# Last edge stage of a graph kernel: rows added on TensorE, a fifth written by ScalarE, the larger taken by VectorE

## The edit

TensorE copies the gathered left rows into a bank by a product with the identity and adds the right rows to it in the same way. ScalarE writes a fifth of the sum into a tile of its own. VectorE takes the larger of the bank and that tile in one pass, in place of an add and a multiply-and-max. ScalarE's new pass stands at the head of its block. GpSimd's wait for a free buffer is on TensorE's sum now, beside the wait on ScalarE's scaled rows as before.

```diff
--- before.py
+++ after.py
@@ -274,6 +274,7 @@
         c.xl = [tile() for _ in range(GATHERED)]
         c.xr = [tile() for _ in range(GATHERED)]
         c.z = tile()
+        c.ease = tile2()
         c.pv = tile2()
         c.row = [tile(P, LANES * GROW) for _ in range(2)]
         c.own_l, c.own_r = tile2(), tile2()
@@ -287,6 +288,8 @@
         c.fixs = sb("c_fixs", [P, 4, H1])
         c.fixo = sb("c_fixo", [P, GROW])
         c.self_scored = sem("c_self_scored")
+        c.summed = sem("c_summed")
+        c.eased = sem("c_eased")
         c.feats = sem("c_feats")
         c.softened = sem("c_softened")
         c.exps = sem("c_exps")
@@ -609,7 +612,7 @@
                         eng.wait_ge(c.src_in[k], slot(back(s, 2), 16 * LANES))
                         eng.wait_ge(c.dst_in[k], slot(back(s, 2), 16 * LANES))
                     if since(s, GATHERED):
-                        eng.wait_ge(c.feats, total(back(s, GATHERED), 4))
+                        eng.wait_ge(c.summed, total(back(s, GATHERED), 1))
                         eng.wait_ge(c.weighted, total(back(s, GATHERED), LANES * H1))
                     eng.sem_inc(c.go, 1)
                     for tab, col, buf, done in ((xl_d, srcs, c.xl, c.src_in), (xr_d, dsts, c.xr, c.dst_in)):
@@ -1023,17 +1026,15 @@
                 return ap[:, 0:2 * step].rearrange("p (k x) -> p k x", x=step)[:, :, 0:MC].rearrange("p k (h i) -> p k h i", i=HS)[:, :, :, i0:i1]
 
             def edge_scores(g):
-                k, n = parity(g), ring(g, GATHERED)
-                eng.wait_ge(c.src_in[k], slot(g, 16 * LANES))
-                eng.wait_ge(c.dst_in[k], slot(g, 16 * LANES))
+                k = parity(g)
+                eng.wait_ge(c.summed, total(g, 1))
                 if since(g, 1):
-                    eng.wait_ge(c.feats, total(back(g, 1), 4))
-                eng.tensor_tensor(c.z, c.xl[n], c.xr[n], ALU.add).then_inc(c.feats, 1)
-                eng.wait_ge(c.feats, part(g, 4, 1))
-                eng.scalar_tensor_tensor(out=c.z, in0=c.z, scalar=0.2, in1=c.z, op0=ALU.mult, op1=ALU.max).then_inc(c.feats, 1)
-                eng.wait_ge(c.feats, part(g, 4, 2))
+                    eng.wait_ge(c.feats, total(back(g, 1), 3))
+                eng.wait_ge(c.eased, total(g, 1))
+                eng.tensor_tensor(c.z, bank[k][:, :], c.ease[k], ALU.max).then_inc(c.feats, 1)
+                eng.wait_ge(c.feats, part(g, 3, 1))
                 eng.tensor_tensor(lanes(c.z), lanes(c.z), rows[:, 5:6, :].to_broadcast([P, LANES, P]), ALU.mult).then_inc(c.feats, 1)
-                eng.wait_ge(c.feats, part(g, 4, 3))
+                eng.wait_ge(c.feats, part(g, 3, 2))
                 if since(g, 2):
                     eng.wait_ge(c.softened, total(back(g, 2), SOFTC))
                 eng.tensor_reduce(hc(c.soft[k][:, MC:2 * MC])[:, :, 1:HS].rearrange("p h i -> p i h"),
@@ -1041,7 +1042,7 @@
 
             def maxima_c(g):
                 so = c.soft[parity(g)]
-                eng.wait_ge(c.feats, total(g, 4))
+                eng.wait_ge(c.feats, total(g, 3))
                 if since(g, 1):
                     eng.wait_ge(c.softened, total(back(g, 1), SOFTC))
                 if since(g, 2):
@@ -1344,6 +1345,10 @@
                 if active(g):
                     k = parity(g)
                     so = c.soft[k]
+                    eng.wait_ge(c.summed, total(g, 1))
+                    if since(g, 2):
+                        eng.wait_ge(c.feats, part(back(g, 2), 3, 1))
+                    eng.activation(c.ease[k], bank[k][:, :], ACT.Copy, scale=0.2).then_inc(c.eased, 1)
                     eng.wait_ge(c.softened, part(g, SOFTC, 3))
                     if since(g, 2):
                         eng.wait_ge(c.sums, total(back(g, 2), 2 * LANES))
@@ -1538,6 +1543,18 @@
                     turn(y2_bank[parity(g)], b.y2T, b.turned2)
             steps(eng, B_LAGS, b_step)
             wait_node_stores(eng)
+
+            def c_step(s):
+                g = back(s, 1)
+                if active(g):
+                    k, n = parity(g), ring(g, GATHERED)
+                    if since(g, 2):
+                        eng.wait_ge(c.feats, part(back(g, 2), 3, 1))
+                    eng.wait_ge(c.src_in[k], slot(g, 16 * LANES))
+                    eng.matmul(bank[k][:, :], ident[:, :], c.xl[n], start=True, stop=False)
+                    eng.wait_ge(c.dst_in[k], slot(g, 16 * LANES))
+                    eng.matmul(bank[k][:, :], ident[:, :], c.xr[n], start=False, stop=True).then_inc(c.summed, 1)
+            steps(eng, C_LAGS, c_step)
 
             eng.wait_ge(c.fix_dve, 4)
             for h in range(H1):
```

## What the kernel has to compute

```python
xl = (h @ W_l + b_l).reshape(n, H, C)        # H, C = 4, 32
xr = (h @ W_r + b_r).reshape(n, H, C)
feat = leaky_relu(xl[src] + xr[dst], 0.2)
e = einsum('ehc,hc->eh', feat, att)          # a score for each edge and head
m = segment_max(e, dst); p = exp(e - m[dst]); denom = segment_sum(p, dst)
out = segment_sum((p / denom[dst])[:, :, None] * xl[src], dst)
```

## Where the time went without the edit

| | before |
|---|---|
| measured, median of 3 | 3732.95 us |
| profiled execution, its time | 3739.1 us |
| its span | 3737.3 us |
| VectorE busy over the span | 3009.0 us (81%) |
| GpSimd busy over the span | 2691.0 us (72%) |
| ScalarE busy over the span | 2080.1 us (56%) |
| TensorE busy over the span | 2082.8 us (56%) |
| VectorE busy, 2900 to 3000 us (stage c) | 83.98 of 100 us |
| GpSimd busy, the same | 76.84 of 100 us |
| ScalarE busy, the same | 37.20 of 100 us |
| TensorE busy and granted clock, the same | 0.00 of 100 us, 0.50 |

### Its profile

How to read it: one execution, slowest core, us unless ns; L and a number is a source line. 1 busy time by engine, 2 the same in 40 slices (tenths; PEclk the granted TensorE clock), 3 DMA queues, 4 the chain that set the end, 5 groups by cost and what they waited for, 6 DMA issues and landing times. The chain is left out here.

```text
span 3737.3 us, 60778 instructions
## 1 busy us (share of the span) xinstructions
PE 2082.8 (56%) x9450; PEld 1453.8 (39%) x9450; DVE 3009.0 (81%) x12862; ACT 2080.1 (56%) x6720; POOL 2691.0 (72%) x2654
## 2 busy tenths in 40 slices
PE   5898888988859889999988300000000000555554
PEld 4777666777736666666666300000000000222211
DVE  5777777777769889999999588888887887678887
ACT  1332332333249999999999433333333333577777
POOL 5777777777747777777776477777777775777774
PEclk9999999999979999999999655555555555677777
DMA  3444444444434444444444344444444443566665
GB/s 93 136 135 136 136 139 140 134 135 135 133 105 157 153 153 153 153 159 157 158 155 141 103 121 127 127 129 128 128 128 128 123 129 105 155 202 190 188 202 167
DMA packets 264931, 530.23 MB, mean 142 GB/s; under 512 B 58029, under 2 KB 60529, under 8 KB 264577
## 3 DMA queue, kind: packets, MB, share of 16 engines
q1 hardware_dynamic: 189169, 370.96, 29.1%
q0 software_dynamic: 75408, 156.24, 16.5%
HBM read 318.76 MB, written 208.20 MB: 141 GB/s over the span
## 5 line engine op out<-in xcount | busy, mean ns | idle before, releaser
L1544 PE MATMUL bank<-c_fixm,onesq 128*128 128x128 f32 x8 | 2.0, 438 | 1044.5 <-DVE c_fixt L1114 1044.5
L617 POOL DMA_INDIRECT arena<-xl_d,srcs x392 | 394.8, 1007 | 147.6 <-issue 119.3
L646 POOL DMA_INDIRECT arena<-gat_d,a_lasti x392 | 396.3, 1011 | 137.2 <-issue 132.6
L690 ACT ACTIVATE arena<-arena,b_ln_nbias,b_ln_rstd 128x128 f32<-128x128 f32 x1176 | 473.0, 492 | 17.1 <-DVE b_ln_nbias L678 17.1
L617 POOL DMA_INDIRECT arena<-xr_d,dsts x392 | 393.0, 1003 | 119.5 <-issue 78.0
L553 POOL DMA_INDIRECT arena<-in_x,srcs x392 | 375.0, 957 | 142.7 <-issue 142.4
L558 POOL DMA_INDIRECT arena<-in_x,dsts x392 | 384.7, 981 | 119.5 <-issue 99.1
L586 POOL DMA_INDIRECT arena<-agg_d,a_lasti x392 | 373.9, 954 | 120.5 <-issue 97.2
L1544 PEld LDWEIGHTS bank<-c_fixm,onesq 128*128 128x128 f32 x8 | 1.8, 328 | 1044.5 <-issue 1044.5
L1426 PE MATMUL bank<-ident,arena 128*128 128x128 f32 x1568 | 262.5, 292 | 228.1 <-DMA arena<-in_x,srcs 151.4
L753 DVE CUSTOM_DVE_ANT_0 arena<-bank,arena 128x129 f32<-128x129 f32 x784 | 197.3, 289 | 187.6 <-PE bank L1446 163.7
(11 more groups left out here) (207 smaller groups left out, 6645.2 us busy)
## 6 DMA issues: line engine op xcount, KB each, us to landing
state_d<-arena SPq DMA_DIRECT2D x98, 520.0 KB
gat_d<-arena SPq DMA_DIRECT2D x98, 272.0 KB, 2.6
agg_d<-arena SPq DMA_DIRECT2D x98, 256.0 KB
arena<-in_xT SPq DMA_DIRECT2D x98, 256.0 KB
arena<-in_x SPq DMA_DIRECT2D x98, 256.0 KB
x_d<-arena SPq DMA_DIRECT2D x98, 256.0 KB
xl_d<-arena SPq DMA_DIRECT2D x98, 256.0 KB
xr_d<-arena SPq DMA_DIRECT2D x98, 256.0 KB
```

The costliest lines, as they stand in the source:

```text
L617: eng.indirect_dma_start(buf[ring(s, GATHERED)][:, j * P:(j + 1) * P], None, tab[:, :], bass.IndirectOffsetOnAxis(ap=col[:, at_col + j:at_ ...
L646: eng.indirect_dma_start(d.g[s % 4][:, j * GROW:(j + 1) * GROW], None, gat_d[:, :], bass.IndirectOffsetOnAxis(ap=a.lasti[:, n:n + 1].bitca ...
L690: eng.activation(dst[:, j * P:(j + 1) * P], src[:, j * P:(j + 1) * P], ACT.Identity, bias=ln.nbias[:, j:j + 1], scale=ln.rstd[:, j:j + 1]) ...
```

## A guess before measuring

GpSimd's issuing was taken to bound the last edge stage at 10.43 us a block, with VectorE going from 10.1 to about 10.3 us beneath it; only two to three microseconds at the end remained, giving 3735 us, between 3718 and 3764.

## Timing with the edit

About level: a run takes 0.5% more time than it did.

The changed kernel takes 3754.76 us (median of five, 3748.56 to 3755.66) against 3732.95 us before (median of five, 3728.03 to 3735.6). The ratio is 1.005, with a 95% interval of 1.0037 to 1.0063: about half a per cent slower. The profiled execution took 3751.57 us with a span of 3749.7 us, against 3739.1 and 3737.3 us before, so this pair of profiles shows 12.4 us of the difference: the profiled execution of the kernel before was slower than each of its five timed ones.

The account below looks back on a forecast made before the run.

Parts of the forecast that it names:

- most likely no change: Whole kernel: chance 0.65 for within 0.2%, 0.13 for faster and 0.22 for slower by over 0.2%.
- The one way to a slower kernel that was named: Last edge stage: handovers half a microsecond longer, VectorE's chain 10.8 us a block, GpSimd waits; about 3768 us.
- GpSimd's issuing bounds the stage: Last edge stage: eight gathers a block at 1.304 us make 10.43 us on GpSimd, and VectorE waits for it.
- A gather keeps GpSimd busy for 999 ns: Last edge stage: each gather's busy time, with 0.305 us idle ahead of it, eight gathers in each of 98 blocks.
- slightly shorter, a few microseconds at most: GpSimd's gathers could run slightly shorter with VectorE less busy; a few microseconds at most.
- VectorE's budget: VectorE's time per block of the last edge stage: 10.1 becomes about 10.3 us, still under GpSimd's 10.43.
- About 0.9 us of waiting for ScalarE: Each block: VectorE waits about 0.9 us for ScalarE's fifth, written only after the previous block's closing row copy.
- 0.73 us saved: Each block: one VectorE pass of 0.69 us is taken away, with its gap 0.73 us.
- the gather buffers were to cover it: Last edge stage: four gather buffers cover the added latency, leaving only the last block's on the path to the end.
- TensorE's products at about 1 us each: Each block: TensorE's two products, about 1 us each, perhaps more at lower clock, run while VectorE is on the block before.
- Two to three microseconds at the end of the stage: End of the last edge stage: the last block's added latency stays on the path, two to three microseconds, once.

## Looking back

### Why the prediction was right in its range and wrong in its reason

The forecast was 3735 us, between 3718 and 3764, and most likely no change. The measured 3754.76 us lies in the range, and on the less likely side. The one way to a slower kernel that was named, handovers so long that GpSimd has to wait for a buffer, did not happen; that another loss stayed inside the range is luck.

- **GpSimd's issuing bounds the stage: right.** The idle time ahead of 360 gathers of the right rows is 109.7 us before and after, 0.305 us each; GpSimd never waits longer for a consumer. What the gathers take longer therefore shows in the span.
- **A gather keeps GpSimd busy for 999 ns, taken as a constant: this is the step that failed.** It is 0.943 us alone, and more if it starts while VectorE runs a pass whose two inputs both lie in SBUF: then it ends 0.81 us after that pass. The forecast had VectorE's lighter load make gathers "slightly shorter, a few microseconds at most". They became longer: 787.8 us in all before, 796.9 us after, and the right rows' gathers 1051 ns on average for 999.
- **The main cause of the slowdown is that VectorE's passes with two SBUF inputs hold gathers, and that the change moved the remaining ones to worse instants.** The add and the multiply-and-max that the change took away had cost the gathers 17.7 us. The product with the attention row, which stayed, rose from 6.3 to 21.3 us, the passes for the nodes' own edges from 17.1 to 24.5 us and the running sums from 6.9 to 10.5 us: 26.0 us more for 17.7 us less, 8.3 of the 9.2 us that the gathers lost.
- **Why the product's share rose.** TensorE's sum waits for the last right row to land, so VectorE's passes follow that row's gather, and the next gathers follow it at their own pace. In two blocks read from the timeline the product starts 6.4 and 6.5 us after that gather's start, and the fifth gather after it starts at 6.6 us, just inside the product. That happened in 55 of the 98 blocks, and these gathers lost 18 of the 21.3 us. With the product reading its sum from a bank, and all passes and their lengths kept, the kernel took 3735.92 us; with a 96-column product more on TensorE that makes the sum later, it took 3732.71 us.
- **The Trainium skill has the rule behind this**, on the page "SBUF — State Buffer", section "SBUF: two separate sides": VectorE and GpSimd share one pair of SBUF ports under an exclusive lock, which a VectorE instruction with two SBUF inputs takes against a GpSimd instruction that reads SBUF, and whichever starts first has the pair for its whole instruction. For VectorE's pass the traces agree: 65 gathers that started in the product with two SBUF inputs took 1.27 us on average, 53 that started in it with a bank as one input took 0.94 us. For the gather they do not: the multiply-and-max for the nodes' own edges that starts 0.15 us into a gather takes its usual 0.69 us, and of the 2047 passes of 512 columns with two SBUF inputs in the six traces that start 0.03 us or more into a gather none takes over 0.71 us. That it is the reading of the row numbers that is held is not shown by any run here.
- **VectorE's budget: the outcome right, the reason not.** About 0.9 us of waiting for ScalarE was to come for 0.73 us saved, since ScalarE had to finish a row copy of the block before; the gather buffers were to cover it, and they did. But ScalarE waited for TensorE's sum, 54.7 of the 55.4 us of idle time ahead of 91 of its passes. In the block read from the timeline the row copy ended at 2603.08 and the sum at 2603.80, and VectorE, free at 2602.91, went on at 2604.64: 1.73 us. VectorE's mean wait ahead of a block went from 0.70 to 1.53 us; as GpSimd sets the pace, it mostly fills the time that VectorE's work left free, and is no check of the 0.9 us.
- **TensorE's products at about 1 us each, run while VectorE is on the block before: mis-sized.** A product is two records, also in the row that the forecast read (196 records for 98 products), and takes 2.08 us. The sum ended 0.89 us after VectorE was done with the block before. That cost VectorE a wait and GpSimd none, and it is part of what puts VectorE's passes where they fall. The new work of TensorE and ScalarE costs nothing by itself: with the sums made but VectorE's old passes kept, the kernel took 3736.78 us beside 3736.06 us for the kernel before.
- **Two to three microseconds at the end of the stage: right.** From the last gather of the stage to the next step of GpSimd the trace has 17.3 us before (3138.71 to 3155.97) and 19.4 us after (3149.44 to 3168.88).

In the pair of profiles, gathers (9.2 us by the timeline) and this end (2.1 us) make 11.3 of 12.4 us; the stage also began 1.8 us later, and what follows it took 0.5 us less. The medians differ by 21.8 us, and single executions of the kernel before spread over 16 us; how the meetings of gathers and passes vary from one execution to the next was not measured, so the rest stays open.

### What to carry to other kernels

Where GpSimd issues gathers back to back and sets the pace, count VectorE's passes with two SBUF inputs as a cost to GpSimd, even if VectorE has time to spare: one input in a bank made the same pass free for the gathers, and with two products reading a bank the changed kernel took 3717.52 us beside 3736.06 us for the kernel before. The gain of one such step can come back in part elsewhere: with the first product alone in a bank the add of the own edges cost the gathers 18.1 us for 7.2. When VectorE's passes follow the gathers at a nearly constant distance, a change of latency anywhere in the chain moves the meetings together; look at where the passes fall against the starts of the gathers before a change of half a per cent is put down to the work it adds or takes away. VectorE's busy time fell by 69.8 us and did not show it; the mean of one gather did.

### What was not expected of the hardware

- The hold is sharp: lengthened gathers end 0.81 to 0.82 us after the pass in nearly all cases, in every kernel profiled here, and one that starts as little as 0.05 us after the pass does can reach 1.46 us. One that starts earlier in the pass is not held; the pass is lengthened instead, to 0.77 us at most.
- A sum by head, one SBUF input and 688 ns long, holds no gather: 61 that started in it took 0.94 us on average.
- Making a result later sped the kernel up: a 96-column product more on TensorE in each block, 3732.71 us for 3754.76 us.
